# Residual and both output sums added up in PSUM by products with the identity

## The diff under test

Before head 27 TensorE puts the residual of each tile into a PSUM bank, by a product of the identity with X. After the last head the even and the odd sums are no longer added by VectorE: ScalarE scales the even sum to OT and half of the odd one to OU, VectorE the other half, and TensorE adds both to the residual's banks, by products of their blocks with the identity, which turn them as well. VectorE reads the statistics and the rows of the normalisation from those banks, and takes both tiles' statistics before it quantises the first tile. ScalarE copies the banks to X for the last residual addition. The new buffer OU lies behind OT, in words that the feed-forward buffers had, which move up.

```diff
+        OU = a.take([KC, TOK])
...
+        RESIDUAL_HEAD = 27
...
+                if h == RESIDUAL_HEAD:
+                    for T in range(NT):
+                        pe.matmul(ps[:, 5 + T], ident, X[:, T], start=True, stop=False, skip_group_check=True)
                 output(h)
+            def add_turned(T, src, last):
+                for n in range(KC):
+                    if last:
+                        pe.wait_ge(ot_odd[n // 2], n % 2 + 1)
+                    else:
+                        pe.wait_ge(ot_even, n + 1)
+                    mm = pe.matmul(ps[:, 5 + T, n * P:(n + 1) * P], src[:, n, T * P:(T + 1) * P], ident,
+                                   start=False, stop=last, skip_group_check=True)
+                return mm
             for T in range(NT):
-                for n in range(KC):
-                    pe.wait_ge(ot_ready, n + 1)
-                    mm = pe.transpose(ps[:, 5 + T, n * P:(n + 1) * P], OT[:, n, T * P:(T + 1) * P], ident)
-                mm.then_inc(x2_tr, 1)
+                add_turned(T, OT, False)
+            for T in range(NT):
+                add_turned(T, OU, True).then_inc(x2_tr, 1)
...
             def down(T, ch):
                 pe.wait_ge(z_ready, 3 * T + ch + 1)
+                if ch == 0:
+                    pe.wait_ge(x2_copied, T + 1)
...
# VectorE: ln_stats(n, src) and ln_apply(n, T, src, done) take their source as an argument
-            for n in range(KC):
-                v.wait_ge(ot_even, n + 1)
-                v.wait_ge(o_done[n // 2], NH)
-                v.scalar_tensor_tensor(OT[:, n], ps[:, O_BANK[1][n // 2], n % 2 * TOK:(n % 2 + 1) * TOK], SO[:, NH - 1, n:n + 1],
-                                       OT[:, n], ALU.mult, ALU.add).then_inc(ot_ready, 1)
-            def residual_a(T):
-                v.wait_ge(x2_tr, T + 1)
-                v.tensor_tensor(X[:, T], X[:, T], ps[:, 5 + T], ALU.add).then_inc(x2_ready, 1)
-                v.wait_ge(x2_ready, T + 1)
-                ln_stats(4 + T, T)
+            for n in range(2, KC):
+                v.wait_ge(o_done[1], NH)
+                v.tensor_scalar(OU[:, n], ps[:, O_BANK[1][1], n % 2 * TOK:(n % 2 + 1) * TOK], SO[:, NH - 1, n:n + 1], None,
+                                ALU.mult).then_inc(ot_odd[1], 1)
...
             def quantise_x(T):
-                ln_apply(4 + T, T, x3_ready)
+                ln_apply(4 + T, T, ps[:, 5 + T], x3_ready)
...
             for T in range(NT):
-                residual_a(T)
+                v.wait_ge(x2_tr, T + 1)
+                ln_stats(4 + T, ps[:, 5 + T])
+            for T in range(NT):
                 quantise_x(T)
...
# ScalarE, behind the scaling of the even sum into OT
+            for n in range(2):
+                act.wait_ge(o_done[0], NH)
+                act.activation(OU[:, n], ps[:, O_BANK[1][0], n % 2 * TOK:(n % 2 + 1) * TOK], ACT.Identity,
+                               scale=SO[:, NH - 1, n:n + 1]).then_inc(ot_odd[0], 1)
             act.activation(warm, mhalf, ACT.Silu)
+            def x2_copy(T):
+                act.wait_ge(x3_ready, T + 1)
+                act.activation(X[:, T], ps[:, 5 + T], ACT.Copy).then_inc(x2_copied, 1)
...
+            x2_copy(0)
             x_turned(0)
             silu(0, 0)
+            x2_copy(1)
             silu(0, 1)
```

More of the change, by code:

```diff
@@ L217, in build @@
             rope_mul k_turned v_tr v_ready s_done s_step s_exp p_ready c_done c_hi c_lo
-            x2_tr x2_ready ff_size ff_step identb_ready
+            x2_tr x2_copied ff_size ff_step identb_ready
             x3_ready x_step x_scaled x_clip x_ready xq_tr xq_ready g_done g_silu inter_ready
@@ L225, in build @@
          rope_mul, k_turned, v_tr, v_ready, s_done, s_step, s_exp, p_ready, c_done, c_hi, c_lo,
-         x2_tr, x2_ready, ff_size, ff_step, identb_ready,
+         x2_tr, x2_copied, ff_size, ff_step, identb_ready,
          x3_ready, x_step, x_scaled, x_clip, x_ready, xq_tr, xq_ready, g_done, g_silu, inter_ready,
@@ L240, in build @@
         o_scaled = [[sem(f"o_scaled_{a}{n}") for n in ("01", "23")] for a in ("even", "odd")]
-        ot_even, ot_ready = sem("ot_even"), sem("ot_ready")
+        ot_even, ot_odd = sem("ot_even"), [sem(f"ot_odd{n}") for n in ("01", "23")]
         GROUPS = UNITS // BANKS
@@ L644, in _, with ln_stats @@
         def _(v):
-            def ln_stats(n, T):
+            def ln_stats(n, src):
                 k = n % 2
-                v.bn_stats(stats[:, k], X[:, T]).then_inc(ln_step, 1)
+                v.bn_stats(stats[:, k], src).then_inc(ln_step, 1)
                 v.wait_ge(ln_step, 3 * n + 1)
@@ L652, in ln_stats, with ln_apply @@
                 v.tensor_scalar(vare[:, k], mv[:, k, 1:2], LN_EPS, None, ALU.add).then_inc(ln_step, 1)
-            def ln_apply(n, T, done):
+            def ln_apply(n, T, src, done):
                 k = n % 2
                 v.wait_ge(ln_root, n + 1)
-                v.tensor_scalar(XN[:, T], X[:, T], mv[:, k, 0:1], rstd[:, k], ALU.subtract, ALU.mult).then_inc(done, 1)
+                v.tensor_scalar(XN[:, T], src, mv[:, k, 0:1], rstd[:, k], ALU.subtract, ALU.mult).then_inc(done, 1)
             def ff_scales(c):
@@ L722, in _ @@
             v.wait_ge(x_in, 16)
[L723 to L726, removed]
+            ln_stats(0, X[:, 0])
+            ln_stats(1, X[:, 1])
+            ln_apply(0, 0, X[:, 0], xn_ready)
+            ln_apply(1, 1, X[:, 1], xn_ready)
             v.wait_ge(consts_in, 16)
@@ L754, in residual_x @@
                 v.wait_ge(x1_ready, T + 1)
-                ln_stats(2 + T, T)
+                ln_stats(2 + T, X[:, T])
             def x1_low(T):
@@ L799, in _ @@
             residual_x(0)
-            ln_apply(2, 0, x1n_ready)
+            ln_apply(2, 0, X[:, 0], x1n_ready)
             ff_rounded(1)
@@ L803, in _ @@
             x1_low(0)
-            ln_apply(3, 1, x1n_ready)
+            ln_apply(3, 1, X[:, 1], x1n_ready)
             x1_low(1)
@@ L985, in last_residual @@
                 v.wait_ge(d_done, T + 1)
+                v.wait_ge(x2_copied, T + 1)
                 v.scalar_tensor_tensor(OUT[:, T], ps[:, 5 + T], UNIT8 * UNIT8, X[:, T], ALU.mult, ALU.add).then_inc(y_ready, 1)
             for T in range(NT):
-                residual_a(T)
+                v.wait_ge(x2_tr, T + 1)
+                ln_stats(4 + T, ps[:, 5 + T])
+            for T in range(NT):
                 quantise_x(T)
```

## The computation

```python
x = x + cross_attention(layernorm(x), ctx_4096)        # x: 64 x 32 x 512
# the second layer: 32 heads, 4-bit weights, a scale for each 128 rows (one head) and output column
w_o = (qw_o - 8) * jnp.repeat(scales_o, 128, axis=0)   # 4096 x 512
x = x + self_attention(layernorm(x)) @ w_o
# the third layer: both factors of each product are rounded in blocks of 32 with a shared exponent
h = mx_quant(layernorm(x), 3)
x = x + mx_linear(silu(h @ wq_gate.T) * (h @ wq_up.T), w_down)   # hidden width 1376
```

## Where the time went without the edit

| What | before |
|---|---|
| median of 3 executions | 261.05 us (259.13 to 261.71) |
| the profiled execution, its own time | 257.95 us |
| its span on the slowest core | 256.2 us |
| TensorE matmul busy | 193.0 us (75%) |
| VectorE busy | 194.9 us (76%) |
| ScalarE busy | 166.5 us (65%) |
| GpSimd busy | 25.2 us (10%) |
| mean granted TensorE clock of that core | 0.818 |

### Profiler output for the unedited kernel

One profiled execution on the slowest core, in us unless ns is written; L12 is line 12 of the kernel. 1 busy time (PEld: TensorE's weight loads), 2 busy tenths in 40 slices (PEclk: granted clock), 3 DMA queues, 4 the chain that ended last, 5 costly groups with the idle time before them and its releaser, 6 DMA issues.

```text
span 256.2 us, 4340 instructions; the slowest of 8 cores (251.2 to 256.2 us)
## 1 busy us (share of the span) xinstructions
PE 193.0 (75%) x1670; PEld 124.8 (49%) x1670; DVE 194.9 (76%) x325; ACT 166.5 (65%) x373; POOL 25.2 (10%) x40
## 2 busy tenths in 40 slices
PE   0398999884777977987797949739967868719954
PEld 0276897321543534834573528527835546503422
DVE  1329734979708999899669990999795999787993
ACT  2322465673599999799979870962699968701431
POOL 0200003013000010000001010100000000001770
PEclk9999888865578886888888885775899999956999
DMA  6999995978981398522732662170599401400002
GB/s 164 278 316 326 328 326 112 150 127 166 241 147 22 63 216 171 87 43 54 219 79 43 124 117 52 25 139 3 107 194 190 76 3 32 82 3 0 0 0 82
DMA packets 26579, 31.41 MB, mean 123 GB/s; under 512 B 18488, under 2 KB 18872, under 8 KB 26560
## 3 DMA queue, kind: packets, MB, share of 16 engines
q1 hardware_dynamic: 23680, 20.66, 31.0%
q0 software_dynamic: 2880, 10.49, 24.3%
HBM read 36.78 MB, written 0.52 MB: 146 GB/s over the span
## 4 chain that ended last, share of the span: by engine, by line
PE 32%; DVE 31%; ACT 21%; issue 8%; DMA 4%; POOL 1%; SPq 1%; POOLq 1%; DVEq 0%; ACTq 0%
ACT ps L1079 9%; PE ps L492 5%; PE ps L514 5%; DMA region<-wq_t 4%; PE ps L566 4%; PE ps L407 4%; PE ps L426 3%; PE ps L528 3%; ACT region L1094 3%; DVE region L828 3%; DVE region L870 3%; PE ps L599 2%; DVE FI L705 2%; ACT ps L1143 2%; ACT FT L1012 2%
## 5 line engine op out<-in xcount | busy, mean ns | idle before, releaser
L492 PE MATMUL ps<-lnT,WR 128*128 128x256 f16 x384 | 65.5, 319 | 12.0 <-ACT ps L1079 4.9
L1079 ACT ACTIVATE ps<-ps,RQ 128x256 f32<-128x256 f32 x144 | 56.5, 575 | 15.3 <-PE ps L492 15.1
L492 PEld LDWEIGHTS ps<-lnT,WR 128*128 128x128 f16 x384 | 37.1, 110 | 39.3 <-ACT ps L1079 19.3
L566 PE MATMUL ps<-region,WR 128*128 128x256 f16 x256 | 34.2, 280 | 9.9 <-DVE ps L909 4.1
L1143 ACT ACTIVATE ps<-ps,RO 128x256 f32<-128x256 f32 x90 | 35.0, 571 | 7.4 <-PE ps L566 7.1
L566 PEld LDWEIGHTS ps<-region,WR 128*128 128x128 f16 x256 | 23.4, 99 | 20.1 <-issue 15.3
L1193 POOL DMA_DIRECT2D WR<-pieces x20 | 11.2, 563 | 126.2 <-PE ps L492 94.3
L1012 ACT ACTIVATE FT<-FA 128x1408 bf16<-128x1408 bf16 x12 | 17.9, 1494 | 4.3 <-DMA FA<-ff 4.3
L828 DVE TENSOR_TENSOR region<-region,CT 128x512 f32<-128x512 f32 x32 | 19.9, 684 | 0.0
L1094 ACT ACTIVATE region<-ps,SQ 128x256 f32<-128x256 f32 x48 | 19.8, 668 | 0.0
L665 DVE TENSOR_SCALAR FM<-FT 128x2816 uint16<-128x2816 uint16 x6 | 5.3, 889 | 18.4 <-ACT FT L1012 18.4
(11 more groups left out here) (112 smaller groups left out, 298.0 us busy)
## 6 DMA issues: line engine op xcount, KB each, us to landing
WR<-pieces POOLq DMA_DIRECT2D x20, 512.0 KB, 7.3
FA<-ff SPq DMA_DIRECT2D x12, 704.0 KB, 11.4
region<-ctx SPq DMA_DIRECT2D x8, 512.0 KB, 15.7
region<-wq_t SPq DMA_DIRECT2D x1, 1024.0 KB, 10.8
region<-wk SPq DMA_DIRECT2D x1, 1024.0 KB, 13.7
X<-x SPq DMA_DIRECT2D x1, 512.0 KB, 4.4
out<-region SPq DMA_DIRECT2D x2, 256.0 KB, 2.1
region<-FM SPq DMA_TRANSPOSE x12, 4.0
```

The source lines that it names most:

```text
L492: mm = pe.matmul(ps[:, b, m * TOK:(m + 1) * TOK], w, lnT[:, z, g], start=(g == 0 and m == 0 and z == 0), stop=(z == 1), skip_group_check=True)
L566: mm = pe.matmul(ps[:, bank, n % 2 * TOK:(n % 2 + 1) * TOK], w, CX[:, z, h], start=(h < 2 and n % 2 == 0 and z == 0), stop=(z == 1), skip_ ...
L1079: ins = act.activation(at, at, ACT.Identity, scale=RQ[:, g, 2 * u + m:2 * u + m + 1])
```

## Timing with the edit

Run time went up by 0.74%.

Over 22 executions each, the kernel before took 259.19 us (257.38 to 263.07) and the changed kernel 261.59 us (257.96 to 266.19). The ratio is 1.0074, with a 95% interval of 1.0045 to 1.0102: about 1.9 us slower (1.2 to 2.6). It compares undisturbed executions alone, so it is a little lower than the quotient of the two medians.

A forecast was written before the change was run, and what follows sets the result against it. TensorE was taken to set the pace in heads 27 to 31, with one chain behind; later statistics (+0.15), their order and PSUM reads came to +0.7 us for tile 0 and in sum: 261.6 us, range 259.4 to 264.0.

The forecast's parts named there:

- the way to the slow side: Fp32 products of 512 columns, and those with fresh weights in the tail, at twice the rate: about +2.2 us, 264.0 us.
- The price of a product: On TensorE, fp32 products: 0.27 us each for 256 columns, 0.55 for 512 before head 27, 0.14 each in the tail.
- The heads end 0.9 us later: Heads 27 to 31: two fp32 products add 1.1 us, idle hides 0.2, so the last head ends about 0.9 later.
- Behind the last head, ScalarE's odd sums are what tile 0 waits for: Tail: ScalarE's odd sums end at 223.1, tile 0 is complete near 223.4, statistics start at 223.45 instead of 223.29: +0.15 us.
- Both tiles' statistics first: Before tile 0's normalisation: tile 1's 1.1 us set fills the 0.68 us root wait; start near 225.65 instead of 225.07.
- Reading PSUM: +0.1 us: Tile 0's normalisation: reading PSUM adds about 0.1 us, within +0.7 in all for tile 0.
- Tile 1's gain ends in idle time: Tile 1 gains over 2 us on VectorE, lost because VectorE later idles 0.69 us for TensorE's gate product through ScalarE's SiLU.
- ScalarE's copies cost nothing: The copies of the residual to SBUF run on idle ScalarE, adding nothing to the sum.

## Afterwards

### Why the time fell in the range although the sum missed

The main cause of the slowdown is the price of fp32 products with the identity that lie open on TensorE: two of 512 columns before head 27, 1.72 us, of which 1.44 us reached the end of the last head, and 16 of 128 columns behind it, 3.97 us, where 8 transposes had taken 1.94. The kernel became 1.9 us slower (ratio 1.0074, 1.0045 to 1.0102). With the residual's two products moved to heads 19 and 23, where TensorE idles for VectorE, the last head ends 1.44 us sooner (whole kernel 1.0047 of the time before); with the odd sum added by VectorE, so that 8 products are left behind the last head instead of 16, the statistics start 1.04 us sooner after it (1.0052). Neither total alone is clear of the changed kernel's; with both, and the statistics tile by tile, the ratio is 0.9998 (0.9975 to 1.0020), which is.

The prediction gave 261.6 us and "within 1%", and the measured change fell there. Its sum was +0.7 us; the trace shows +2.4 and the ratio +1.9. That the measured median is 261.59 us is luck: the forecast started from 261.05 us, the median of three executions, and over 22 executions the kernel before took 259.19. A start 1.9 us too high made up for a change that was put more than 1 us too low. The range had room for the larger change because the prediction named products at twice its price as the way to the slow side, and what came was 1.6 to 1.8 times.

- **The price of a product: the step that failed.** The prediction read a row of 16 fp32 matmul instructions of 256 columns in 4.38 us as 16 products, 0.27 us each. The code has 8 there: a product is two instructions, 0.55 us. The row's granted clock of 0.81 made up for a part of the slip, as the changed instructions ran at 1.00, where the same 8 products take 3.62 us. So a product of 512 columns, put at 0.55 us, took 0.86, and one of 128 columns, put at 0.14, took 0.25.
- **The heads end 0.9 us later.** They ended 1.44 us later. Two products hold TensorE for 1.72 us instead of the 1.1 forecast; some 0.2 to 0.3 us were hidden, as said. That TensorE sets the pace from head 27 on was right.
- **Behind the last head, ScalarE's odd sums are what tile 0 waits for.** This was wrong as well. The prediction had the statistics about 1.75 us after the last head, 0.7 sooner than before; they came after 2.95 us. ScalarE was done 1.5 us before tile 0 was; TensorE's 16 products took 3.97 us without a pause, and tile 0 was complete only with the twelfth, four of these being tile 1's. Only with the products ordered by tile does TensorE's block grow, by 0.28 us, as it meets ScalarE's sums.
- **Both tiles' statistics first.** The prediction put two sets one behind the other at 1.1 us each, 2.2 us up to the normalisation instead of 1.78: +0.4, and +0.6 with the later start of the statistics. The two sets took 2.03 us: +0.25. The second tile's statistics take 1.0 us, and over 0.7 of that falls into the wait for the root, as the prediction had said.
- **Reading PSUM: +0.1 us.** The normalisation takes 0.80 us from PSUM and 0.55 from SBUF: +0.25. The statistics take 0.69 to 0.70 us from either.
- **Tile 1's gain ends in idle time: right.** VectorE then idles 1.86 us before the first gated product, against 0.69 before the change, and from tile 0's turn to the end it is 24.4 us in both kernels, with 16 gate products in 6.37 us behind the turn.
- **ScalarE's copies cost nothing: right.** The first takes 0.60 us, and ScalarE had idled 2.99 us before it.

### What to carry to other kernels

Adding up in PSUM by a product with the identity takes an addition off VectorE, but an fp32 product of 512 columns was four times as dear here as a 16-bit one (0.86 against 0.21 us), and it cost nothing only where TensorE waited anyway: ask of the place, not of the engine's average of 72% busy. Even then the total came out as before the change (0.9998). Before a row of the trace is taken as a price, compare its count with the number of operations in the code, and its granted clock with that of the place where the price is to hold. And after work is moved to another engine, ask again what that engine's queue holds in front of the result that is wanted first: of the 12 products up to tile 0's completion, four were tile 1's.

### What the runs showed of the hardware

**An fp32 product is two recorded instructions, and one of 512 columns takes as long as four 16-bit ones.** It takes 2 x 0.43 = 0.86 us at a granted clock of 1.00; bf16 products of 512 columns in the changed kernel's down projection, at the same clock, take (1.67 - 1.03) / 3 = 0.21 us each, from its rows of 7 and of 4 products:

```profile
252.47 1.03 PE L641 MATMUL ps<-region 128*128 128x512 bf16 x4
...
253.50 1.67 PE L641 MATMUL ps<-region 128*128 128x512 bf16 x7
```

An fp32 transpose is one instruction: the 8 in front of the residual addition, before the change, were recorded as 8. The Trainium skill, "FP8 and Floating Point Precision", section "TensorE Precision Notes", says that a true fp32 product makes four passes through the array; the trace agrees, with 0.86 against 0.21 us.

**VectorE's fp32 tensor_scalar is slower from PSUM, its bn_stats is not:** 0.80 against 0.55 us, and 0.70 against 0.69. The Trainium skill, "VectorE: DVE Perf Modes", section "Why PSUM operands drop a tier", says that an fp32 operand in PSUM holds such an operation to its single rate; the trace agrees, with 0.25 us more for 512 columns.

**TensorE's clock did not change the account of the tail.** In the heads and the products behind them the granted clock is 1.00 in both kernels (216.3 to 223 us before, 215.9 to 226 after). The windows of the idle stretch before the gate products and of their first part, of the kernel before and then of the changed one (stretch, its length, busy time and count of TensorE, weight loads, VectorE, ScalarE and GpSimd, then the granted clock, the share of the DMA engines and GB/s):

```profile
223.00:228.70 5.70, 0.00 (x0) 0.00 (x0) 4.71 (x12) 0.00 (x0) 0.56 (x1) 0.71 0.01 1
228.70:233.00 4.30, 3.54 (x11) 1.36 (x12) 3.40 (x9) 0.60 (x1) 0.55 (x1) 0.50 0.02 4
```

```profile
226.00:231.00 5.00, 0.00 (x0) 0.00 (x0) 4.69 (x13) 0.60 (x1) 1.11 (x2) 1.00 0.00 2
231.00:235.00 4.00, 3.23 (x11) 1.35 (x12) 3.55 (x7) 0.60 (x1) 0.00 (x0) 0.51 0.00 0
```

After 5.8 us of idle before the change and 5.1 after it, the gate products start at the lower level (0.5, 1.2 GHz) in both, though TensorE had 2 us more of products just before. The busier tail brought no better clock in the stretch behind it.
